# A message-passing kernel on one core: one-hots as the stationary operand of the node sums, and message sums kept in PSUM

## The chip, the core and the metric

The kernel runs on 1 core of a Trainium2 chip. The metric is the time of one execution on the device in microseconds (us). A core has four engines that compute, TensorE (PE), VectorE (DVE), ScalarE (ACT) and GpSimd (POOL), and SyncE (SP), which here only starts DMAs. Each engine takes its instructions in order; they meet at semaphores.

## What is computed

The reference is one layer of a graph network with attention and a mixture of experts. The change lies in its first part, which makes a message for each of 50,000 edges and adds it into the edge's target node:

```python
xn = layernorm(x)                              # 3125 nodes x 256
e = edge_attr @ W_edge + b_edge                # 50000 edges x 128 -> 256
msg = relu(xn[src] + e)
agg = segment_sum(msg, dst, 3125)              # dst is sorted
h = (1 + eps) * xn + agg
h = batchnorm(relu(h @ W1 + b1) @ W2 + b2)
x = x + relu(h) + linear_attention(xn)
x = x + top2_of_8_experts(layernorm(x))
```

All of it is float32, 1e-5 in the norms.

## The kernel before

**Groups.** The edges are cut into 66 groups of 768 = 6 tiles of 128; group 65 has one tile. A group has 3 pairs of tiles, and a pair fills one PSUM bank (banks 2, 3 and 4, each 128x512). Since `dst` is sorted, the targets of a group fit a window of 128 nodes whose start is read from a table; if any group should not fit, further passes (the `If` blocks) run, which these inputs do not need.

**What a group goes through.** SP loads its edge attributes (L428). TensorE transposes them (`transpose_edges`, L439, banks 0 and 1), ScalarE copies them to SBUF (`copy_edges`, L484), TensorE multiplies them with `W_edge` (`embed_edges`, L450) into banks 2 to 4. POOL has gathered the rows `xn[src]` meanwhile, one indirect DMA for each tile (L775), 391 in all, into a ring of six pair buffers `xg`. VectorE adds gather and product (`add_nodes`, L526) into `msg` in SBUF, ScalarE applies relu in place (`relu_messages`, L498). VectorE has made a one-hot matrix of each tile's targets (`mark_from_psum`, L508, or `mark_window`, L502). TensorE multiplies message by one-hot (`aggregate`, L476): the message is the stationary operand in two halves of 128 features, the one-hot the moving one, twelve float32 matmuls for a group, into bank 5. The sums come out with features on partitions, and VectorE adds them to the window of `hT` (`add_window`, L544).

A group's messages and one-hots have two buffers, by `n % 2`. In step `n` of the loop each engine works on a group of its own: TensorE transposes group `n+1`, embeds `n` and aggregates `n-1`; VectorE adds the window of `n-2` and the nodes of `n`. `embed_edges` waits until the sums of the group before have left its bank.

**What else rides in the loop.** Groups 0 to 50 carry the attention's first half, a tile of 125 nodes every two groups: `mix_kv` (L924), `mix_q` (L932) and `mix_context` (L941) on TensorE, their exponentials on ScalarE (L1248 to L1258), and `mix_h` (L1571), `mix_k` (L1584), `mix_q` (L1589) on VectorE. Groups 52 to 64 carry its second half: `attn_den` (L972) and `attn_out` (L983) on TensorE, two reciprocals of 128x224 a group (`attn_inverse`, L1604) and every second group a product (`attn_norm`, L1610) on VectorE. All along, 64 pieces of expert weights are split into a high and a low half: loaded by SP (L569), rounded on ScalarE (`round_high`, L581), subtracted on VectorE (`round_low`, L587), stored by SP (L574, L575). Every sixth group VectorE reads six window starts into registers (`windows_from`, L1615). In steps 51 to 55 SP also loads the raw `x` again into `xs` (L662, ten DMAs), which is needed when the layer's result is added to it (L1743, L1770).

**After the loop** a memset (L1697) raises `edges_done`; then come the two linear layers (L1040 to L1063), the batch norm, the routing and the experts' blocks (L1138 to L1176). Those multiply with operands of type float32r, a rounded high half and a low half, where the loop's matmuls are float32.

The order of the work on each engine is that of the code, written out by hand in one loop for each engine. The body of VectorE's loop reads, cut:

```python
if n >= 2:
    add_window(dve, n - 2, starts[(n - 2) % GT], mixed_by(n + 1), n == 2)
mark_from_psum(dve, n, n % 2)
mix_k(n // 2)
attn_inverse(c, 2 * late)
add_nodes(dve, n, n % 2)
mix_q(n // 2 - 1)
starts = windows_from(n - 1)
round_low(dve, n - 3)
attn_inverse(c, 2 * late + 1)
attn_norm(c)
```

## Time and profile before

| what | value |
|---|---|
| runs, median (lowest to highest) | 1011.75 us (1010.46 to 1012.76), 3 runs |
| the profiled execution | 1009.37 us |
| its span, first to last instruction | 1007.6 us |
| mean granted TensorE clock | 0.967 |
| first gather begins | 43.02 us |
| last gather begins | 543.90 us |
| `edges_done` raised (L1697 begins) | 559.63 us |

Times inside the profile count from the span's start. In a row that begins with a time, the first number is the start and the second the length, both in us; `x3` means three instructions merged into one row, `[2.03 <-DMA ...]` that the engine had been idle for 2.03 us before and what ended the wait. PE is TensorE's matmuls, PEld its weight loads, which run beside them. One float32 matmul of the program appears as two PE instructions, one float32r matmul as one. The length of a matmul in a row holds its way through the array; how fast matmuls follow each other is read from their starts. The same holds for VectorE, where an instruction may start before the row of the one ahead has ended.

### The profile page before, as it was taken

To read this page: it belongs to the slowest core of one execution; us is meant where nothing else is said; L and a number is where in the kernel's file an instruction comes from. 1 tells how busy PE (TensorE), PEld (TensorE's weight loads), DVE (VectorE), ACT (ScalarE), POOL (GpSimd) and SP (SyncE) were. 2 spreads that over 40 slices of the span, in tenths; PEclk is the share of its full clock that TensorE was granted. 3 is DMA by queue.
4 is the path that set the end of the run, shared out by engine and by line. 5 is a ranking of instruction groups with operands and counts; after the bars stand their busy time and mean duration, and the time that the engine had idled before them with its cause. 6 is when DMAs were issued, how large, how long until landed. Compare 5 with 4: busy or idle time off the path is not lost.

```text
span 1007.6 us, 17432 instructions
## 1 busy us (share of the span) xinstructions
PE 926.4 (92%) x6055; PEld 824.6 (82%) x6055; DVE 601.8 (60%) x1098; ACT 538.3 (53%) x1064; POOL 544.6 (54%) x527
## 2 busy tenths in 40 slices
PE   5899999999999999999999975379999999999995
PEld 4677889889888888897888765368999999999994
DVE  5555665565665565568989778835554454555442
ACT  2744545445545455445545564836555666555552
POOL 3277777777777777777774004023444444444433
PEclk8899999999999999999999998589999999999998
DMA  9667888877878878799775105459799789888722
GB/s 247 198 165 231 264 259 266 254 253 251 277 243 260 274 252 262 249 304 324 248 241 184 43 1 182 168 201 384 236 312 308 239 289 301 279 253 301 244 42 28
DMA packets 93173, 234.59 MB, mean 233 GB/s; under 512 B 20425, under 2 KB 37843, under 8 KB 84122
## 3 DMA queue, kind: packets, MB, share of 16 engines
q1 hardware_dynamic: 56694, 116.95, 33.9%
q0 software_dynamic: 29136, 64.72, 26.5%
q10 hardware_dynamic: 7252, 51.75, 12.8%
q8 instruction: 52, 0.85, 0.3%
q14 instruction: 39, 0.32, 0.1%
HBM read 183.81 MB, written 50.23 MB: 232 GB/s over the span
## 4 chain that ended last, share of the span: by engine, by line
PE 59%; POOL 13%; DMA 10%; DVE 8%; issue 7%; ACT 2%; DVEq 0%; POOLq 0%; SPq 0%; ACTq 0%
PE banks L1154 15%; POOL work L775 13%; PE banks L1174 10%; DMA work<-node_table,srcT 8%; PE banks L476 7%; PE banks L450 7%; PE banks L1176 5%; PE banks L924 3%; PE banks L983 2%; PE banks L439 2%; PE banks L1063 2%; PE banks L1051 1%; DVE work L526 1%; PE banks L1138 1%; DMA wts<-in_src 1%
## 5 line engine op out<-in xcount | busy, mean ns | idle before, releaser
L775 POOL DMA_INDIRECT work<-node_table,srcT x391 | 382.9, 979 | 151.6 <-issue 109.8
L498 ACT ACTIVATE work<-work 128x512 f32<-128x512 f32 x195 | 120.9, 630 | 127.0 <-DVE work L526 126.3
L476 PEld LDWEIGHTS banks<-work 128*128 128x128 f32 x1560 | 184.2, 192 | 4.5 <-DVE hT L544 1.1
L476 PE MATMUL banks<-work 128*128 128x128 f32 x1560 | 184.8, 275 | 0.7 <-DVE hT L544 0.7
L450 PE MATMUL banks<-w_edge,eaT 128*128 128x256 f32 x780 | 179.1, 379 | 0.0
L526 DVE TENSOR_TENSOR work<-banks,work 128x512 f32<-128x512 f32 x195 | 128.0, 682 | 69.5 <-DMA work<-node_table,srcT 55.1
L824 POOL DMA_INDIRECT out<-work,row_i x54 | 86.5, 1601 | 141.5 <-ACT work L1444 118.9
L1154 PE MATMUL banks<-xe_hi,wup 128*128 128x256 f32 x864 | 158.8, 285 | 3.8 <-DVE xe_lo L1901 3.8
L450 PEld LDWEIGHTS banks<-w_edge,eaT 128*128 128x128 f32 x780 | 143.1, 190 | 17.0 <-issue 0.2
L1174 PE MATMUL banks<-wdown,hid_hi 128*128 x432 | 155.9, 403 | 0.0
L1909 DVE TENSOR_TENSOR hid_lo<-wts,hid_hi 128x512 fp32r<-128x512 f32 x108 | 72.4, 691 | 134.7 <-ACT hid_hi L1421 134.7
L1154 PEld LDWEIGHTS banks<-xe_hi,wup 128*128 128x128 f32 x864 | 136.1, 194 | 5.5 <-DVE xe_lo L1901 4.3
L1154 PE MATMUL banks<-xe_lo,wup 128*128 128x256 f32 x432 | 123.0, 285 | 0.0
L1176 PE MATMUL banks<-wdown,hid_lo 128*128 x432 | 121.3, 281 | 0.0
L484 ACT COPY eaT<-banks 128x768 f32<-128x768 f32 x65 | 51.9, 799 | 115.8 <-PE banks L439 115.7
L814 POOL DMA_INDIRECT work<-token_table,tok_i x54 | 55.6, 1030 | 98.3 <-DVE tok_i L1885 46.8
L1428 ACT ACTIVATE wts<-banks,b1T 128x256 f32<-128x256 f32 x216 | 90.7, 472 | 27.8 <-PE banks L1154 22.6
L1174 PEld LDWEIGHTS banks<-wdown,hid_hi 128*128 128x128 f32 x432 | 81.2, 188 | 18.9
L1154 PEld LDWEIGHTS banks<-xe_lo,wup 128*128 128x128 f32 x432 | 83.8, 194 | 0.0
L1176 PEld LDWEIGHTS banks<-wdown,hid_lo 128*128 128x128 f32 x432 | 81.8, 189 | 0.0
L1421 ACT CAST hid_hi<-wts 128x512 fp32r<-128x512 f32 x108 | 64.1, 621 | 0.0
L439 PEld LDWEIGHTS banks<-ident,work 128*128 128x128 f32 x391 | 46.2, 141 | 21.0 <-issue 18.2
(258 smaller groups left out, 1199.1 us busy)
## 6 DMA issues: line engine op xcount, KB each, us to landing
wup<-split_table ACTq DMA_DIRECT2D x24, 2048.0 KB, 9.7
work<-in_edge_attr SPq DMA_DIRECT2D x65, 384.0 KB, 5.1
wts<-in_L_ffn_W SPq DMA_DIRECT2D x64, 256.0 KB, 4.6
split_table<-raw_hi SPq DMA_DIRECT2D x64, 256.0 KB, 2.6
split_table<-raw_lo SPq DMA_DIRECT2D x64, 256.0 KB, 4.2
wdown<-split_table SPq DMA_DIRECT2D x8, 2048.0 KB, 9.7
work<-node_table,srcT POOLq DMA_INDIRECT x391, 4.5
wup<-split_table SPq DMA_DIRECT2D x3, 2048.0 KB, 8.2
```

Of the source, the lines that this page charges most:

```text
L439: last = nc.tensor.transpose(bank[j // 3][:, (j % 3) * P:(j % 3 + 1) * P], ea[:, u, j], ident[:])
L450: last = nc.tensor.matmul(b[:, k * DIM:(k + 1) * DIM], eaT[:, u, 2 * q + k], w_edge[:], start=True, stop=True)
L476: last = nc.tensor.matmul(bank[5][:, h * P:(h + 1) * P], msg[:, u, j, h * P:(h + 1) * P], onehot[:, u, j], start=(j == 0), stop=(j == GT - 1))
L498: nc.scalar.activation(msg[:, u, 2 * q:2 * q + 2], msg[:, u, 2 * q:2 * q + 2], ACT.Relu).then_inc(msg_ready, 1)
L526: nc.vector.tensor_tensor(msg[:, u, 2 * q:2 * q + 2], bank[2 + q][:].rearrange("p (k c) -> p k c", k=2), xg[i % RING], ALU.add).then_inc(s ...
L775: pool.indirect_dma_start(out=xg[i % RING][0:rows, j % 2], out_offset=None, in_=node_table, in_offset=bass.IndirectOffsetOnAxis(ap=srcT[0: ...
L824: pool.indirect_dma_start(out=out, out_offset=bass.IndirectOffsetOnAxis(ap=row_i[:, i:i + 1], axis=0), in_=ys[:, i % YS], in_offset=None, ...
L1154: last = nc.tensor.matmul(bank[1 + q][:, (c % 2) * BLOCK:(c % 2 + 1) * BLOCK], w[:, s, cols], x[:, u, k], start=(k == 0 and m == 0), stop= ...
L1174: nc.tensor.matmul(b[:].rearrange("p (s c) -> p s c", s=2), hid_hi[:, u, k, cols], w_pair[:, :, k * DIM:(k + 1) * DIM], start=(k == 0), st ...
L1176: last = nc.tensor.matmul(b[:, 0:DIM], hid_lo[:, u, k, cols], w_set[:, k * DIM:(k + 1) * DIM], start=False, stop=(k == HID_CHUNKS - 1), sk ...
L1428: nc.scalar.activation(hid[:, u, c], bank[1 + q][:, (c % 2) * BLOCK:(c % 2 + 1) * BLOCK], ACT.Gelu, bias=b1T[:, bass.ds(e, 1), c]).then_in ...
L1909: nc.vector.tensor_tensor(hid_lo[:, u, 2 * q:2 * q + 2], hid[:, u, 2 * q:2 * q + 2], hid_hi[:, u, 2 * q:2 * q + 2].bitcast(F32), ALU.subtr ...
```

## The change

Messages are kept as two float32r halves, `msg_hi` and `msg_lo`, and the one-hots are float32r too.

- `add_nodes` writes its sum back into the PSUM bank. ScalarE's relu reads it there and writes `msg_hi` (`high_messages`). A new VectorE instruction for each pair writes `msg_lo`, the relu of the sum less `msg_hi` (`low_messages`, 195 of them and one for the tail). All three stand behind the third sum of the group and behind `round_low`. A bank is free for the next group's product only after its low half.
- `aggregate` takes the one-hot as the stationary operand and the message, 256 wide, as the moving one: twelve float32r matmuls for a group, high and low for each tile. It begins when all low halves are there, and it comes after the attention's matmuls of its step, `attn_out` excepted. The sums now have nodes on partitions: ScalarE copies them to SBUF (`copy_sums`), TensorE transposes them in the next step (`turn_sums`, two transposes), and `add_window` takes them from there.
- On VectorE `add_window` moves behind the one-hot and `mix_k`, and `mix_q` moves ahead of the sums. On ScalarE `round_high` moves ahead of the relus and the copy of the next group's attributes behind the attention's exponentials.
- `msg_hi` and the copied sums lie in the space of `xs`, so the raw `x` is loaded again only after `edges_done`, and ScalarE waits ahead of its loop until the node table has been made (`rows_ready`).

The diff, cut to its core:

```diff
-msg = view(work, 4608, 2, GT, DIM)
-onehot = view(work, 7680, 2, GT, P)
+msg_lo = nc.alloc_sbuf_tensor_at("msg_lo", [P, 2, GT, DIM], F32R, offset=work_offset + 4 * 4608)
+msg_hi = nc.alloc_sbuf_tensor_at("msg_hi", [P, 2, GT, DIM], F32R, offset=xs_offset)
+sums = xs[:, 12]
+onehot = nc.alloc_sbuf_tensor_at("onehot", [P, 2, GT, P], F32R, offset=work_offset + 4 * 7680)
...
+def pair_sum(q):
+    return bank[2 + q][:].rearrange("p (k c) -> p k c", k=2)
...
         if not fresh:
-            pe.wait_ge(sums_done, PAIRS * (n - 1) + q + 1)
+            pe.wait_ge(msg_low, PAIRS * (n - 1) + q + 1)
         b = bank[2 + q]
...
-def aggregate(pe, n, u, fresh=False):
+def aggregate(pe, n, u, fresh=False, tiles=GT):
     if not fresh:
         pe.wait_ge(agg_read, n)
     pe.wait_ge(onehot_ready, n + 1)
+    pe.wait_ge(msg_low, PAIRS * (n + 1))
+    for j in range(tiles):
+        for m in (msg_hi, msg_lo):
+            last = nc.tensor.matmul(bank[5][:, 0:DIM], onehot[:, u, j], m[:, u, j],
+                                    start=(j == 0 and m is msg_hi), stop=(j == tiles - 1 and m is msg_lo))
+    last.then_inc(agg_ready, 1)
+
+def turn_sums(pe, n):
+    pe.wait_ge(sums_copied, n + 1)
     for h in range(HALVES):
-        for j in range(GT):
-            if h == 0 and j % 2 == 0:
-                pe.wait_ge(msg_ready, PAIRS * n + j // 2 + 1)
-            last = nc.tensor.matmul(bank[5][:, h * P:(h + 1) * P], msg[:, u, j, h * P:(h + 1) * P], onehot[:, u, j],
-                                    start=(j == 0), stop=(j == GT - 1))
-    last.then_inc(agg_ready, 1)
+        last = nc.tensor.transpose(bank[5][:, DIM + h * P:DIM + (h + 1) * P], sums[:, h * P:(h + 1) * P], ident[:])
+    last.then_inc(turned, 1)
...
+def copy_sums(act, n):
+    act.wait_ge(agg_ready, n + 1)
+    nc.scalar.copy(sums, bank[5][:, 0:DIM]).then_inc(sums_copied, 1)
...
-def relu_messages(act, n, u):
+def high_messages(act, n, u):
     for q in range(PAIRS):
         act.wait_ge(sums_done, PAIRS * n + q + 1)
-        nc.scalar.activation(msg[:, u, 2 * q:2 * q + 2], msg[:, u, 2 * q:2 * q + 2], ACT.Relu
-                             ).then_inc(msg_ready, 1)
+        nc.scalar.activation(msg_hi[:, u, 2 * q:2 * q + 2], pair_sum(q), ACT.Relu
+                             ).then_inc(msg_high, 1)
+
+def low_messages(dve, n, u, pairs=range(PAIRS)):
+    for q in pairs:
+        dve.wait_ge(msg_high, PAIRS * n + q + 1)
+        nc.vector.scalar_tensor_tensor(out=msg_lo[:, u, 2 * q:2 * q + 2], in0=pair_sum(q), scalar=0.0,
+                                       in1=msg_hi[:, u, 2 * q:2 * q + 2].bitcast(F32), op0=ALU.max, op1=ALU.subtract
+                                       ).then_inc(msg_low, 1)
...
-def add_nodes(dve, n, u):
-    for q in range(PAIRS):
+def add_nodes(dve, n, u, pairs=range(PAIRS)):
+    for q in pairs:
         i = PAIRS * n + q
         dve.wait_ge(e_ready, i + 1)
         dve.wait_ge(xg_in[i % RING], 32 * (i // RING + 1))
-        nc.vector.tensor_tensor(msg[:, u, 2 * q:2 * q + 2],
-                                bank[2 + q][:].rearrange("p (k c) -> p k c", k=2),
-                                xg[i % RING], ALU.add).then_inc(sums_done, 1)
+        nc.vector.tensor_tensor(pair_sum(q), pair_sum(q), xg[i % RING], ALU.add).then_inc(sums_done, 1)
...
 def add_window(dve, n, start, mixed, fresh=False):
-    dve.wait_ge(agg_ready, n + 1)
+    dve.wait_ge(turned, n + 1)
     if not fresh:
         dve.wait_ge(agg_read, n)
     dve.wait_ge(mx_h, mixed)
     w = hT[:, :, bass.ds(start, WINDOW)]
-    nc.vector.tensor_tensor(w, bank[5][:, 0:DIM].rearrange("p (h c) -> p h c", h=HALVES),
+    nc.vector.tensor_tensor(w, bank[5][:, DIM:2 * DIM].rearrange("p (h c) -> p h c", h=HALVES),
                             w, ALU.add).then_inc(agg_read, 1)
...
             store_split(sp, n - STORE_LAG)
         if n >= RAWS + 3:
             load_raw(sp, n - 3)
-        c = n - 2 * TILES - 1
-        if 0 <= c < CHUNKS:
-            for d, s in node_rows(a["x"], xs[:, c * CHUNK_TILES:(c + 1) * CHUNK_TILES], c):
-                sp.dma_start(s, d).then_inc(x_again, 16)
...
     sp.wait_ge(edges_done, 1)
+    for c in range(CHUNKS):
+        for d, s in node_rows(a["x"], xs[:, c * CHUNK_TILES:(c + 1) * CHUNK_TILES], c):
+            sp.dma_start(s, d).then_inc(x_again, 16)
...
     for n in range(GROUPS):
         if n + 1 < GROUPS:
             transpose_group(n + 1)
+        if n >= 2:
+            turn_sums(pe, n - 2)
         if n < GROUPS - 1:
...
-        if n >= 1:
-            aggregate(pe, n - 1, (n - 1) % 2, n == 1)
         if n < 2 * TILES:
             if n % 2 == 0:
...
         if n >= DEN0 and (n - DEN0) % 2 == 0 and (n - DEN0) // 2 < COL_CHUNKS:
             attn_den((n - DEN0) // 2)
+        if n >= 1:
+            aggregate(pe, n - 1, (n - 1) % 2, n == 1)
         if n >= DEN0 + 3 and (n - DEN0 - 3) % 2 == 0:
             attn_out((n - DEN0 - 3) // 2)
-    aggregate_tail(pe, GROUPS - 1, (GROUPS - 1) % 2)
+    turn_sums(pe, GROUPS - 2)
+    aggregate(pe, GROUPS - 1, (GROUPS - 1) % 2, tiles=1)
+    turn_sums(pe, GROUPS - 1)
...
+    act.wait_ge(rows_ready, CHUNKS)
     for n in range(GROUPS):
-        if n + 1 < GROUPS:
-            copy_group(n + 1)
+        if n >= 2:
+            copy_sums(act, n - 2)
         if 1 <= n <= 2 * TILES:
...
+        if n + 1 < GROUPS:
+            copy_group(n + 1)
...
+        if n >= 2:
+            round_high(act, n - 2)
         if n < GROUPS - 1:
-            relu_messages(act, n, n % 2)
+            high_messages(act, n, n % 2)
         else:
...
-        if n >= 2:
-            round_high(act, n - 2)
...
+    for n in range(GROUPS - 2, GROUPS):
+        copy_sums(act, n)
...
             h_group(n + 1)
         last = n == GROUPS - 1
         if n >= 2:
-            add_window(dve, n - 2, starts[(n - 2) % GT], mixed_by(n + 1), n == 2)
+            dve.wait_ge(agg_ready, n - 1)
...
+        if n % 2 == 0 and 2 <= n <= 2 * TILES:
+            mix_q(n // 2 - 1)
         if n == 2 * TILES:
             mask_context()
+        if n >= 2:
+            add_window(dve, n - 2, starts[(n - 2) % GT], mixed_by(n + 1), n == 2)
         c, late = (n - DEN0 - 1) // 2, (n - DEN0 - 1) % 2
         if 0 <= c < COL_CHUNKS and not last:
             attn_inverse(c, 2 * late)
+        if not last:
+            add_nodes(dve, n, n % 2, range(PAIRS - 1))
         if last:
             add_tail(dve, n, n % 2)
         else:
-            add_nodes(dve, n, n % 2)
-        if n % 2 == 0 and 2 <= n <= 2 * TILES:
-            mix_q(n // 2 - 1)
...
+            add_nodes(dve, n, n % 2, (PAIRS - 1,))
         if n >= 1 and (n - 1) % GT == 0:
             starts = windows_from(n - 1)
         if n >= 3:
             round_low(dve, n - 3)
+        if last:
+            low_tail(dve, n, n % 2)
+        else:
+            low_messages(dve, n, n % 2)
```

VectorE, a group in the loop's second half (an even one of groups 52 to 64). The table is the whole of its work; `ISA` is a register instruction of `add_window`. Before:

```order
L544 ISA [waits mx_h,agg_read,agg_ready]
L544 TENSOR_TENSOR hT<-banks,hT 128x2x128
L502 TENSOR_TENSOR work<-iota_f,relT 128x768
L1604 RECIPROCAL wts<-wts 128x224 [waits den_out]
L526 TENSOR_TENSOR work<-banks,work 128x512 [waits xg_in0,e_ready]
L526 TENSOR_TENSOR work<-banks,work 128x512 [waits xg_in1,e_ready]
L526 TENSOR_TENSOR work<-banks,work 128x512 [waits xg_in2,e_ready]
L587 TENSOR_TENSOR raw_lo_52<-wts,raw_hi_49 128x512 [waits split_stored0,raw_high]
L1604 RECIPROCAL wts<-wts 128x224 [waits den_out]
```

The same group in the changed kernel:

```order
L524 TENSOR_TENSOR onehot<-iota_f,relT 128x768 [waits agg_ready]
L562 ISA [waits mx_h,agg_read,turned]
L562 TENSOR_TENSOR hT<-banks,hT 128x2x128
L1632 RECIPROCAL wts<-wts 128x224 [waits den_out]
L548 TENSOR_TENSOR banks<-banks,work 128x512 [waits xg_in0,e_ready]
L548 TENSOR_TENSOR banks<-banks,work 128x512 [waits xg_in1,e_ready]
L548 TENSOR_TENSOR banks<-banks,work 128x512 [waits xg_in2,e_ready]
L605 TENSOR_TENSOR raw_lo_55<-wts,raw_hi_52 128x512 [waits split_stored0,raw_high]
L513 SCALAR_TENSOR_TENSOR msg_lo<-banks,msg_hi 128x512 [waits msg_high] x3
L1632 RECIPROCAL wts<-wts 128x224 [waits den_out]
```

Three instructions of 128x512 are new in front of the second reciprocal; the window's sum now stands behind the one-hot.

TensorE in the same stretch, from the last product of a group to the transposes of the next. Before:

```order
L450 MATMUL banks<-w_edge,eaT 128x256 [waits sums_done]
L450 MATMUL banks<-w_edge,eaT 128x256
L476 MATMUL banks<-work 128x128 [waits msg_ready,onehot_ready,agg_read]
L476 MATMUL banks<-work 128x128
L476 MATMUL banks<-work 128x128 [waits msg_ready]
L476 MATMUL banks<-work 128x128
L476 MATMUL banks<-work 128x128 [waits msg_ready]
L476 MATMUL banks<-work 128x128 x7
L972 MATMUL banks<-qT,ksum_m 128x448 [waits den_out]
L972 MATMUL banks<-qT,ksum_m 128x448
```

In the changed kernel, from the last pair of the node sums to the next group's products (ahead of them stand `attn_den`, L989, and ten more like the first two rows):

```order
L475 MATMUL banks<-msg_hi,onehot 128x256
L475 MATMUL banks<-msg_lo,onehot 128x256
L448 MATMUL banks<-ident,work 128x128 [waits eaT_ready,ea_in1]
L448 MATMUL banks<-ident,work 128x128 x5
L482 MATMUL banks<-ident,xs 128x128 [waits sums_copied]
L482 MATMUL banks<-ident,xs 128x128
L459 MATMUL banks<-w_edge,eaT 128x256 [waits msg_low,eaT_ready]
L459 MATMUL banks<-w_edge,eaT 128x256
L459 MATMUL banks<-w_edge,eaT 128x256 [waits msg_low]
```

The node sums moved behind the attention's matmuls, the two transposes of `turn_sums` (L482) are new behind the next group's own, and the products wait for the low halves where they waited for the sums.

## Rows read from the trace of the kernel before

**Rows 1.** the page: busy time, share of the span and instructions of each engine

```profile
PE 926.4 (92%) x6055; PEld 824.6 (82%) x6055; DVE 601.8 (60%) x1098; ACT 538.3 (53%) x1064; POOL 544.6 (54%) x527
```

**Rows 2.** busy time by stretch (us; granted clock, DMA share, GB/s last)

```profile
100.00:425.00 325.00, 320.13 (x2133) 283.44 (x2132) 193.96 (x322) 165.78 (x320) 247.01 (x256) 1.00 0.81 259
425.00:450.00 25.00, 25.00 (x166) 22.54 (x165) 13.24 (x25) 12.86 (x25) 19.15 (x20) 1.00 1.02 292
450.00:475.00 25.00, 22.73 (x139) 18.66 (x138) 21.19 (x26) 11.91 (x21) 19.51 (x19) 1.00 1.03 323
...
560.00:600.00 40.00, 38.35 (x175) 32.55 (x175) 31.25 (x52) 24.86 (x37) 0.00 (x0) 1.00 0.04 14
```

**Rows 3.** the page: the gathers (busy, mean ns of one | idle before)

```profile
L775 POOL DMA_INDIRECT work<-node_table,srcT x391 | 382.9, 979 | 151.6 <-issue 109.8
```

**Rows 4.** timeline, POOL: first gather, a long one, the last one

```profile
43.02 1.19 POOL L775 DMA_INDIRECT work<-node_table,srcT  x1 [32.69 <-DMA node_table<-work]
...
465.31 1.86 POOL L775 DMA_INDIRECT work<-node_table,srcT  x1 [0.30 <-issue]
...
543.90 0.92 POOL L775 DMA_INDIRECT work<-node_table,srcT  x1 [0.30 <-issue]
```

**Rows 5.** timeline, groups 33 and 34

```profile
308.93 0.82 PE L439 MATMUL banks<-ident,work 128*128 128x128 f32 x6
308.96 0.95 POOL L775 DMA_INDIRECT work<-node_table,srcT  x1 [0.30 <-issue]
...
309.59 2.75 PE L450 MATMUL banks<-w_edge,eaT 128*128 128x256 f32 x12
...
312.18 2.84 PE L476 MATMUL banks<-work 128*128 128x128 f32 x24
...
314.24 0.69 DVE L526 TENSOR_TENSOR work<-banks,work 128x512 f32<-128x512 f32 x1 [2.03 <-DMA work<-node_table,srcT]
```

**Rows 6.** timeline, VectorE, groups 51 to 55

```profile
447.10 0.69 DVE L526 TENSOR_TENSOR work<-banks,work 128x512 f32<-128x512 f32 x1 [2.59 <-DMA work<-node_table,srcT]
...
448.30 0.42 DVE L544 TENSOR_TENSOR hT<-banks,hT 128x256 f32 x1
...
465.27 1.09 DVE L1610 SCALAR_TENSOR_TENSOR wts<-wts,qT 128x896 f32<-128x896 f32 x1
466.27 0.42 DVE L544 TENSOR_TENSOR hT<-banks,hT 128x256 f32 x1
...
479.44 0.69 DVE L587 TENSOR_TENSOR raw_lo<-wts,raw_hi 128x512 fp32r<-128x512 f32 x1 [1.61 <-ACT raw_hi L581]
```

**Rows 7.** timeline, VectorE, groups 56 and 57, and group 61

```profile
482.64 0.42 DVE L544 TENSOR_TENSOR hT<-banks,hT 128x256 f32 x1
...
485.30 1.82 DVE L526 TENSOR_TENSOR work<-banks,work 128x512 f32<-128x512 f32 x3
...
487.04 0.68 DVE L587 TENSOR_TENSOR raw_lo<-wts,raw_hi 128x512 fp32r<-128x512 f32 x1
...
496.63 0.42 DVE L544 TENSOR_TENSOR hT<-banks,hT 128x256 f32 x1
...
528.03 0.76 DVE L587 TENSOR_TENSOR raw_lo<-wts,raw_hi 128x512 fp32r<-128x512 f32 x1 [2.26 <-issue]
```

**Rows 8.** timeline, VectorE: group 65 begins; the loop's last instruction

```profile
552.37 0.36 DVE L544 TENSOR_TENSOR hT<-banks,hT 128x256 f32 x1
...
559.63 0.27 DVE L1697 MEMSET eq<- 128x250 f32 x1
```

**Rows 9.** timeline, TensorE, the expert stage

```profile
801.36 0.40 PE L1154 MATMUL banks<-xe_hi,wup 128*128 128x256 f32 x2
...
801.72 0.40 PE L1154 MATMUL banks<-xe_hi,wup 128*128 128x256 f32 x2
```

**Rows 10.** busy time by stretch, an idle spell of TensorE and what followed

```profile
84.60:86.70 2.10, 0.00 (x0) 0.00 (x0) 1.05 (x3) 0.33 (x1) 1.49 (x3) 1.00 0.63 208
87.00:90.40 3.40, 3.40 (x6) 1.26 (x6) 2.15 (x4) 1.03 (x3) 2.49 (x4) 0.50 0.72 189
```

More of the change, by code:

```diff
@@ L307, in build @@
         sums_done = sem("sums_done")
-        msg_ready = sem("msg_ready")
+        msg_high = sem("msg_high")
+        msg_low = sem("msg_low")
+        sums_copied = sem("sums_copied")
+        turned = sem("turned")
         onehot_ready = sem("onehot_ready")
@@ L455, in embed_tail @@
             pe.wait_ge(eaT_ready, n + 1)
-            pe.wait_ge(sums_done, PAIRS * n)
+            pe.wait_ge(msg_low, PAIRS * n)
             nc.tensor.matmul(bank[2][:, 0:DIM], eaT[:, u, 0], w_edge[:], start=True, stop=True).then_inc(e_ready, PAIRS)
-        def aggregate_tail(pe, n, u):
-            pe.wait_ge(agg_read, n)
-            pe.wait_ge(onehot_ready, n + 1)
-            pe.wait_ge(msg_ready, PAIRS * (n + 1))
-            for h in range(HALVES):
-                last = nc.tensor.matmul(bank[5][:, h * P:(h + 1) * P], msg[:, u, 0, h * P:(h + 1) * P], onehot[:, u, 0],
-                                        start=True, stop=True)
-            last.then_inc(agg_ready, 1)
-        def aggregate(pe, n, u, fresh=False):
+        def aggregate(pe, n, u, fresh=False, tiles=GT):
             if not fresh:
@@ L518, in add_tail @@
             dve.wait_ge(xg_in[i % RING], 32 * (i // RING) + 16)
[L519 to L522 removed]
+            nc.vector.tensor_tensor(bank[2][:, 0:DIM], bank[2][:, 0:DIM], xg[i % RING][:, 0], ALU.add).then_inc(sums_done, PAIRS)
+        def add_nodes(dve, n, u, pairs=range(PAIRS)):
+            for q in pairs:
                 i = PAIRS * n + q
```

23 lines of the change are left out of this document (14 added, 9 removed).

## The prediction

> **What bounds the kernel now.** The page's busy shares [rows 1] name TensorE, at 92%, but a share of busy time does not say what sets the pace. The changed code lies in the edge loop, from the first gather at 43.02 us to the memset at 559.63 us [rows 4, 8], more than half of the span. So I read the loop's stretches next [rows 2]: TensorE is busy for 320 of 325 us there, VectorE for 194, and POOL for 247. POOL looks idle for a quarter, yet its own rows say otherwise: a gather takes 0.95 us and the next one begins 0.30 us later [rows 5], and of the 151.6 us that POOL stood idle ahead of its gathers, 32.7 are the wait for the first one [rows 3, 4]. That leaves 118.9 us for 390 gathers, 0.30 us each. **POOL never waits in the loop**: from first start to last start it takes 500.9 us, 1.284 us a gather, 7.7 us a group, and in the middle of the loop VectorE waits for a gather to land [rows 5]. POOL sets the pace there, and TensorE, busy as it is, only keeps up.
>
> The end is different. The last gather begins at 543.90 us but the loop ends 15.7 us later [rows 4, 8]. In groups 52 to 64 VectorE carries two reciprocals a group: it is busy for 21.2 of 25 us [rows 2]. One pair of groups there runs without a stall, from 482.64 to 496.63 us [rows 7]: 13.99 us, 7.00 a group. The stretch as a whole takes 86.1 us for groups 54 to 64 [rows 6, 8], 7.83 a group, so VectorE has 0.83 us a group to spare.
>
> **TensorE: lighter, and off the path.** The twelve float32 matmuls of a group's node sums take 2.84 us from the first one's start to the last one's end [rows 5]. The twelve product instructions ahead of them begin 2.59 us earlier and move as much, so I take 2.6 us for the old node sums. The new ones are twelve float32r matmuls of 256 columns. Such matmuls run in the expert stage: three of them begin every 0.36 us [rows 9], 0.12 us each, so 1.44 us. Two transposes come on top: six begin in 0.66 us [rows 5], 0.11 each, 0.22. TensorE loses 0.9 us of work a group. Price on the path: nothing, since POOL sets the pace up to group 51 and VectorE from there on. Bound from the other side: if a float32r matmul with one-hots stationary cost twice as much (0.24 us; the products' twelve float32 instructions of that width take 2.59 us, 0.22 each [rows 5]), that gain would turn into a loss of 0.5 us a group, a rival below.
>
> **VectorE: three more instructions a group.** No row shows a low half. The nearest is the sum itself, with the same shape, one operand in PSUM and one in SBUF: three follow each other in 1.74 us (485.30 to 487.04, [rows 7]), 0.58 each. I take that: 1.74 us a group. Lower end: 0.565, since the three last 1.82 in all and one 0.69; upper end 0.69, the full length of one [rows 5, 7]. The sum in place in PSUM I cost at nothing more; at the upper end it pays 0.1 us as well.
>
> *Groups 0 to 51.* VectorE is busy for 193.96 of 325 us, in which 256 gathers, 42.7 groups, pass: 4.5 us a group [rows 2]. With 2.1 us more (three of 0.69) it is 6.6 of 7.7; ScalarE, with 165.78 us or 3.9 a group, gains a copy of 0.4. The chain through the engines must fit too. Count from the landing of a group's last gather: third sum 0.6, `round_low` 0.6, lows 1.74, so the banks are free at 1.8, 2.4 and 2.9 us. ScalarE's relus (0.63 each) run beside `round_low` and the earlier lows. TensorE's products of the next group begin at 1.8 and end at 4.7; VectorE's one-hot, `mix_k` or `mix_q`, and the window end by 5.2, two sums by 6.4, and the third then waits for its gather at 7.7. One microsecond is left. The new copy of the sums (0.4 us on ScalarE), the two transposes and the wait of `add_window` for them end by 2.4 us, ahead of their use. Price: nothing, and no gain either, because POOL stays the pacer. `mix_q`, `round_high` and `copy_group` change places under the same cover.
>
> *Does the low half hold up POOL?* Some gathers are long: the one at 465.31 us takes 1.86 instead of 0.95 us, and beside it VectorE runs `attn_norm`, two operands in SBUF [rows 4, 6]. All lengths beyond 0.95 together make 382.9 − 391 × 0.95 = 11.5 us [rows 3]. The low half has one operand in PSUM, as the sums have; I cost it at nothing. The other bound: the loop has some 110 instructions with both operands in SBUF (64 `round_low`, 25 `mix_h`, 15 one-hots of L502, 7 products), 0.1 us of long gathers each, and 156 lows up to group 51 would add 16 us. The Trainium skill (SBUF — State Buffer, "Who interferes with whom") has it that an instruction of VectorE contends with one of GpSimd that reads SBUF when both its inputs lie in SBUF, and with one input there it doesn't. By that rule the price is nothing too, and the sum stays as it is; the long gather beside `attn_norm` agrees.
>
> *Groups 52 and 53.* The reload of `x`, ten DMAs, leaves a stretch in which the DMA queues are full (share 1.02 and 1.03, [rows 2]). Group 51's last gather should land some 5.3 us after its issue, as in [rows 5], near 445.0 us and not at 447.1 [rows 6]. That gains 2.1 us and the three lows take 1.74: group 52 begins near 448, where it begins now (448.30). Two groups at 8.74 us, and 0.8 for a gather still to land, end at 466.3; now 466.27. Zero; without the relief, +2.
>
> *Groups 54 to 64.* Here the lows meet no idle time. 7.00 + 1.74 = 8.74 us a group, eleven groups 96.1, less 0.5 because one more even group than odd ones lacks the product: 95.6. Twice, in groups 55 and 61, VectorE also stands for register reads: waits of 1.61 and 2.26 us [rows 6, 7], some 4 us in all, hidden now. Sum 99.6 against 86.1: **+13.5 us**. TensorE needs less than now, POOL 7.7, so neither is above VectorE's 9.1.
>
> *The end.* Now 7.26 us from group 65's first instruction to the memset [rows 8]. In its place: window 0.6, node sums 1.6, copy 0.45, transposes 0.35, window 0.5, the last tile's sums 0.4, copy, transposes and window again 1.3, `round_low` 0.6: 5.9. **−1.3 us.**
>
> *After the loop.* SP issues ten DMAs of 3.2 MB in all behind `edges_done`. At the 292 GB/s of [rows 2] that is 11 us; between 560 and 600 us the DMA share is 0.04, and `x` is first added behind the batch norm that follows. Nothing; uncovered, it would be the 11 us. ScalarE's new wait is for the node table, which the first gather at 43.02 needs too, in memory already, ahead of any sum. Nothing.
>
> **Sum:** 13.5 − 1.3 = +12.2 us. On the profiled execution, 1009.37 (span 1007.6 and 1.8 around it), that gives 1021.6. The median of the runs, 1011.75, lies 2.4 above that execution; on it, **1024 us**.
>
> **Rivals.**
> 1. *Faster: the lows vanish in waits and POOL paces the loop to its end.* For it: VectorE idles for 3 to 4 of each 25 us in that stretch, and TensorE is relieved. Against it: 7.00 + 1.74 is above POOL's 7.7; the point from which it decides is a low half of 0.23 us. Then the last sums come some 5.3 us behind 543.90, at 549.2, the chain from there 6 us: the loop ends near 555, −4.5 us: 1007.
> 2. *The middle falls off POOL's pace.* The wait of the products for the low halves, the copy and the turn lengthen the chain by more than the microsecond left, or the lows hold up the gathers (the 16 us above). Each 0.1 us over 7.7 costs 5 us in 50 groups; at 8.0 us the time is 1039.
> 3. *Float32r runs at 0.24 us here.* TensorE, busy for 7.5 of 7.6 us a group in the middle [rows 2], would need 0.5 more and fall behind POOL by 0.4 at most: up to +20 on top, 1034 to 1044.
> 4. *The change doesn't reach the pace at all*, because VectorE's stalls at 470 to 550 us (DMA and ScalarE) go with the reload: half of the 13.5 remains, 1017.
> 5. *TensorE's clock falls.* With TensorE idle for 2.1 us from 84.6, the granted clock stands at 0.50 (1.2 GHz) from 87.0 to 90.4 us [rows 10]. In the changed loop it idles for one to two microseconds a group. One such dip costs 1.7 us of matmul time, which the new idle time covers; only if it came in every group would TensorE be the bound, at +20 us or more. The Trainium skill (TensorE: Matmul & The Clock Gate, "What's actually happening") says that the throttled state is the default and activity releases it; by that rule this change, which takes work from TensorE, would bring the slow clock in, and the row at 87.0 agrees. The other waits of TensorE show none: the clock is 1.00 all through 100 to 475 us [rows 2].
>
> **How the numbers follow.** Forecast 0.56 (1019 to 1031: below, stalls of VectorE that the reload caused; above, lows at 0.69, sums 0.1 dearer and no relief), rival 1 0.17, of which 0.03 so mild that no change shows, rival 2 0.10, rival 3 0.04, rival 4 0.09, of which 0.04 within no change, rival 5 0.04. A measurement of this kernel can tell a change from none at about 0.2%, 2 us. Faster 0.14, same 0.03 + 0.04 = 0.07, slower 0.79. Forecast and rival 4 alone hold 0.65, so the range has to take in rivals 1 and 3 and the near half of rival 2: 1007 to 1036. It leaves out rival 5, the far half of rival 2 and the upper half of rival 3, 0.11. The likeliest case's own range is the 1019 to 1031 above.
>
> **What would show it.** Right: gathers still every 1.28 us up to group 50, low halves near 0.58 us apart, VectorE without idle time from 455 us on with 17.5 us for a pair of groups, POOL then waiting for VectorE's sums, the memset near 572 us, nothing new behind it. Wrong: idle rows of VectorE in front of the first reciprocal or of the sums in that stretch (then it isn't the bound), POOL waiting before group 45 (rival 2), a granted clock of 0.50 inside the loop, or a wait for `x` after the batch norm.

## The result and the profile after

The changed kernel takes 1023.57 us (median of 4 runs, 1019.12 to 1025.40) against 1012.25 us beside it (4 runs): a ratio of 1.0101, 95% interval [1.0057, 1.0146]. The forecast was 1024. Its profiled execution took 1022.1 us with a span of 1020.4, 12.8 us above that of before.

The page of the changed kernel, with the engines' shares and three groups (`add_nodes` is L548 now, `low_messages` L513, the gathers L792):

```profile
PE 890.2 (87%) x5405; PEld 769.5 (75%) x5405; DVE 711.2 (70%) x1294; ACT 551.1 (54%) x1130; POOL 551.2 (54%) x527
...
L792 POOL DMA_INDIRECT work<-node_table,srcT x391 | 385.3, 985 | 155.9 <-issue 103.0
...
L548 DVE TENSOR_TENSOR banks<-banks,work 128x512 f32<-128x512 f32 x195 | 129.8, 695 | 55.4 <-DMA work<-node_table,srcT 46.8
...
L513 DVE SCALAR_TENSOR_TENSOR msg_lo<-banks,msg_hi 128x512 fp32r<-128x512 f32 x195 | 122.3, 684 | 2.2 <-issue 2.2
```

TensorE gave up 36 us of busy time, VectorE took on 109. The gathers are 2.4 us longer in all than in [rows 3]: the low halves hold them up hardly or not at all. By stretch (columns as in [rows 2]):

```profile
100.00:425.00 325.00, 292.60 (x1702) 246.09 (x1702) 262.71 (x448) 172.94 (x362) 247.08 (x256) 0.96 0.81 259
...
475.00:500.00 25.00, 21.66 (x113) 16.54 (x112) 24.96 (x33) 13.50 (x26) 19.15 (x19) 1.00 0.72 233
500.00:525.00 25.00, 21.56 (x103) 16.19 (x103) 24.93 (x33) 11.21 (x21) 17.33 (x17) 0.93 0.71 231
```

From 100 to 425 us POOL starts as many gathers as before (256), although VectorE has 69 us more to do there. From 475 us on VectorE has no idle time left (24.96 of 25), and POOL falls behind it. POOL's timeline (the first row is the first gather of group 52):

```profile
441.33 0.95 POOL L792 DMA_INDIRECT work<-node_table,srcT  x1 [0.30 <-issue]
...
507.00 0.94 POOL L792 DMA_INDIRECT work<-node_table,srcT  x1 [1.45 <-DVE banks L548]
...
550.52 0.91 POOL L792 DMA_INDIRECT work<-node_table,srcT  x1 [0.59 <-DVE banks L548]
```

The last gather begins at 550.52 and not at 543.90 [rows 4], because its buffer waits for a sum. The first gather of group 52 begins 0.2 us later than in the kernel before:

```profile
441.12 0.95 POOL L775 DMA_INDIRECT work<-node_table,srcT  x1 [0.30 <-issue]
```

VectorE's timeline of the changed kernel, from the last sum of group 51 on:

```profile
445.71 0.70 DVE L548 TENSOR_TENSOR banks<-banks,work 128x512 f32<-128x512 f32 x1 [1.37 <-DMA work<-node_table,srcT]
...
448.99 0.96 DVE L524 TENSOR_TENSOR onehot<-iota_f,relT 128x768 fp32r<-128x768 f32 x1
...
451.54 1.55 DVE L1632 RECIPROCAL wts<-wts 128x224 f32<-128x224 f32 x1 [1.13 <-ACT wts L1296]
...
467.99 0.95 DVE L524 TENSOR_TENSOR onehot<-iota_f,relT 128x768 fp32r<-128x768 f32 x1
...
478.88 1.87 DVE L548 TENSOR_TENSOR banks<-banks,work 128x512 f32<-128x512 f32 x3
480.75 0.69 DVE L605 TENSOR_TENSOR raw_lo<-wts,raw_hi 128x512 fp32r<-128x512 f32 x1
...
521.04 0.95 DVE L524 TENSOR_TENSOR onehot<-iota_f,relT 128x768 fp32r<-128x768 f32 x1
...
523.70 1.87 DVE L548 TENSOR_TENSOR banks<-banks,work 128x512 f32<-128x512 f32 x3
525.47 0.69 DVE L605 TENSOR_TENSOR raw_lo<-wts,raw_hi 128x512 fp32r<-128x512 f32 x1
526.07 1.88 DVE L513 SCALAR_TENSOR_TENSOR msg_lo<-banks,msg_hi 128x512 fp32r<-128x512 f32 x3
527.87 1.55 DVE L1632 RECIPROCAL wts<-wts 128x224 f32<-128x224 f32 x1
...
538.69 0.95 DVE L524 TENSOR_TENSOR onehot<-iota_f,relT 128x768 fp32r<-128x768 f32 x1
...
564.62 0.19 DVE L534 TENSOR_SCALAR onehot<-iota_f,relT 128x128 fp32r<-128x128 f32 x1
...
571.03 0.27 DVE L1734 MEMSET eq<- 128x250 f32 x1
```

Three sums take 1.77 us (523.70 to 525.47), three low halves 1.80 (526.07 to 527.87). Group 52 begins at 448.99, group 54 at 467.99, a pair of groups takes 17.65 us (521.04 to 538.69), group 65 begins at 564.62, and the loop ends at 571.03. Against [rows 6, 8] the 12.8 us of span divide so:

| piece | before | after | difference | forecast |
|---|---|---|---|---|
| to the start of group 54 | 466.27 | 467.99 | +1.7 | 0 |
| groups 54 to 64 | 86.10 | 96.63 | +10.5 | +13.5 |
| group 65 to the memset | 7.26 | 6.41 | −0.85 | −1.3 |
| from the memset to the end | 448.0 | 449.4 | +1.4 | 0 |

The last line comes from one place, to 0.1 us: the first layer's first eight matmuls. TensorE of the kernel before, then of the changed one:

```profile
559.95 3.27 PE L1040 MATMUL banks<-hT,w 128*128 128x448 f32 x8 [1.54 <-DVE eq L1697]
```

```profile
571.36 4.79 PE L1062 MATMUL banks<-hT,w 128*128 128x448 f32 x8 [1.54 <-DVE eq L1734]
```

They are the same matmuls behind the same wait, 1.5 us longer.

### The profile page after: what moved, and what is told of

It is laid out like the page before. It is cut to its first block, busy times and chain, and to the rows that moved or that the text cites. A ratio compares the mean times of both kernels' runs of the same rounds, so it can differ in the third digit from the quotient of the medians.

```text
span 1020.4 us, 16444 instructions
## 1 busy us (share of the span) xinstructions
PE 890.2 (87%) x5405; PEld 769.5 (75%) x5405; DVE 711.2 (70%) x1294; ACT 551.1 (54%) x1130; POOL 551.2 (54%) x527
## 4 chain that ended last, share of the span: by engine, by line
PE 44%; DVE 18%; POOL 14%; DMA 11%; issue 9%; DVEq 2%; ACT 1%; POOLq 0%; SPq 0%; ACTq 0%
PE banks L1176 15%; POOL work L792 14%; PE banks L1196 10%; DMA work<-node_table,srcT 9%; PE banks L1198 5%; PE banks L459 4%; DVE banks L548 4%; DVE msg_lo L513 3%; DVE wts L1632 2%; PE banks L1085 2%; DVEq L1643 2%; PE banks L1073 1%; PE banks L475 1%; PE banks L1160 1%; DVE raw_lo L605 1%
## 5 line engine op out<-in xcount | busy, mean ns | idle before, releaser
L792 POOL DMA_INDIRECT work<-node_table,srcT x391 | 385.3, 985 | 155.9 <-issue 103.0
L507 ACT ACTIVATE msg_hi<-banks 128x512 fp32r<-128x512 f32 x195 | 116.3, 598 | 189.3 <-DVE banks L548 188.3
L459 PE MATMUL banks<-w_edge,eaT 128*128 128x256 f32 x780 | 195.9, 404 | 21.6 <-DVE msg_lo L513 21.6
L459 PEld LDWEIGHTS banks<-w_edge,eaT 128*128 128x128 f32 x780 | 153.4, 204 | 47.1 <-issue 24.3
L841 POOL DMA_INDIRECT out<-work,row_i x54 | 90.0, 1666 | 152.9 <-DMA out<-work,row_i 96.0
L548 DVE TENSOR_TENSOR banks<-banks,work 128x512 f32<-128x512 f32 x195 | 129.8, 695 | 55.4 <-DMA work<-node_table,srcT 46.8
L513 DVE SCALAR_TENSOR_TENSOR msg_lo<-banks,msg_hi 128x512 fp32r<-128x512 f32 x195 | 122.3, 684 | 2.2 <-issue 2.2
L475 PE MATMUL banks<-msg_hi,onehot 128*128 128x256 f32 x391 | 112.3, 323 | 12.9 <-DVE hT L562 12.9
L475 PE MATMUL banks<-msg_lo,onehot 128*128 128x256 f32 x391 | 97.3, 285 | 0.0
L475 PEld LDWEIGHTS banks<-msg_hi,onehot 128*128 128x128 f32 x391 | 74.9, 192 | 23.0 <-DVE hT L562 16.1
L475 PEld LDWEIGHTS banks<-msg_lo,onehot 128*128 128x128 f32 x391 | 75.2, 192 | 7.1 <-issue 7.0
```

The source lines that it names most:

```text
L459: last = nc.tensor.matmul(b[:, k * DIM:(k + 1) * DIM], eaT[:, u, 2 * q + k], w_edge[:], start=True, stop=True)
L475: last = nc.tensor.matmul(bank[5][:, 0:DIM], onehot[:, u, j], m[:, u, j], start=(j == 0 and m is msg_hi), stop=(j == tiles - 1 and m is ms ...
L507: nc.scalar.activation(msg_hi[:, u, 2 * q:2 * q + 2], pair_sum(q), ACT.Relu).then_inc(msg_high, 1)
L513: nc.vector.scalar_tensor_tensor(out=msg_lo[:, u, 2 * q:2 * q + 2], in0=pair_sum(q), scalar=0.0, in1=msg_hi[:, u, 2 * q:2 * q + 2].bitcast ...
L548: nc.vector.tensor_tensor(pair_sum(q), pair_sum(q), xg[i % RING], ALU.add).then_inc(sums_done, 1)
L792: pool.indirect_dma_start(out=xg[i % RING][0:rows, j % 2], out_offset=None, in_=node_table, in_offset=bass.IndirectOffsetOnAxis(ap=srcT[0: ...
```

## The experiments

Theory A is the forecast's: VectorE bounds groups 54 to 64, POOL everything before. Theory B is that the sums in place and the new order cost the time. Times are medians; each ratio is to runs of the kernel before on the same chip, whose median was 1012.25 to 1013.42 us from one series to the next, so that times of different series compare to about 1 us. The end of a loop (its memset) is from one execution and differs by 3 to 5 us between executions of one loop: r8 has the change's loop and ends it at 573.93 (571.03), r11 that of r10 (563.26 and 558.67).

| run | what | time us | ratio [95%] | memset at |
|---|---|---|---|---|
| r1 | no low halves in 52–64 | 1008.67 | 0.9944 [0.9924, 0.9964] | 557.32 |
| r2 | no low halves in 0–51 | 1026.12 | 1.0114 [1.0083, 1.0145] | 573.63 |
| r3 | before, x loaded late | 1011.46 | 0.9985 [0.9968, 1.0003] | 560.70 |
| r4 | whole float32 messages | 1019.20 | 1.0040 [1.0020, 1.0059] | 568.60 |
| r5 | late: two pairs whole | 1016.59 | 1.0030 [1.0012, 1.0049] | 564.79 |
| r6 | short reciprocals | 1017.93 | 1.0033 [1.0013, 1.0053] | 557.04 |
| r7 | lows twice in 2–51 | 1038.31 | 1.0245 [1.0215, 1.0274] | 587.57 |
| r8 | idle matmuls at the end | 1024.19 | 1.0101 [1.0072, 1.0131] | 573.93 |
| r9 | lows between the sums | 1033.37 | 1.0195 [1.0174, 1.0217] | 581.75 |
| r10 | 1/d on ScalarE | 1012.10 | 0.9988 [0.9972, 1.0003] | 558.67 |
| r11 | r10 with idle matmuls | 1010.74 | 0.9978 [0.9965, 0.9992] | 563.26 |
| r12 | before, 1/d on ScalarE | 1012.43 | 0.9992 [0.9975, 1.0008] | 562.29 |

**Where do the low halves cost? (r1, r2)**

```diff
-    low_messages(dve, n, n % 2)
+    if not no_low(n):      # r1: 52 <= n < 65; r2: n < 52
+        low_messages(dve, n, n % 2)
...
+    halves = (msg_hi,) if no_low(n) else (msg_hi, msg_lo)
```

> In groups 52 to 64 the low halves are left out, on VectorE and in the node sums (there the sums are made of the high halves alone); groups 0 to 51 are those of the change. Theory A (the forecast's: VectorE bounds groups 54 to 64 with its three lows, POOL's gathers pace everything before): VectorE falls from 8.8 to 7.0 us a group, below POOL's 7.7; the memset behind the loop comes at 555 to 558 us instead of 571.0, the time is 1007 to 1011 us. Theory B (the sums in place in PSUM and the new order of the instructions cost the time, not the lows as work of VectorE): a gain of 5 us at most, 1018 us or more. Theory C (TensorE's clock and the moved load of x): 1021 us or more.

> The other half: the low halves are left out in groups 0 to 51, on VectorE and in the node sums, and kept in 52 to 64. Theory A: nothing, because the lows lie in VectorE's waits for the gathers there: memset at 569 to 572 us, 1021 to 1026 us. If the lows lengthened the chain between the engines in the middle or held up the gathers, each 0.1 us a group would come back as 5 us: 1018 us or less, and the first gather of group 52 before 439 us (441.33 in the change).

Without the 39 late ones the time is 1008.67 us, 15 below the change; without the 156 early ones it stays the change's (the intervals overlap), and the first gather of group 52 begins at 441.95 us, no earlier. B and C fall as accounts of the loss, and the lows up to group 51 are covered. r1 also takes half of the late node sums from TensorE, so it does not tell the two engines apart; r6, below, does.

**How much cover is there? (r7)**

```diff
+    if isinstance(n, int) and 2 <= n < 52:
+        nc.vector.scalar_tensor_tensor(out=spare[:, u, 2 * q:2 * q + 2], in0=pair_sum(q), ...)
     nc.vector.scalar_tensor_tensor(out=msg_lo[:, u, 2 * q:2 * q + 2], in0=pair_sum(q), ...)
```

> The change with every low half of groups 2 to 51 computed twice (the first time into spare space that nothing reads): three more VectorE instructions a group, 1.8 us. Theory A, which leaves one microsecond of cover in a group of the middle: the cover is used up, the groups take 8.0 to 8.6 us instead of 7.7, POOL waits for VectorE's sums, first gather of group 52 at 456 to 485 us instead of 441.3, 1038 to 1068 us. If VectorE's waits for the gathers were real slack of any size: no change, 1021 to 1026 us.

POOL now waits for VectorE's sums, as said, but the loss is smaller. POOL's timeline, first gather of group 52:

```profile
451.09 0.94 POOL L796 DMA_INDIRECT work<-node_table,srcT  x1 [1.56 <-DVE banks L552]
```

It begins 9.8 us later than the change's 441.33, 0.20 us a group in 50 groups, where 1.8 us were added: some 1.6 us of cover, not one, and a time at the foot of the range. The stretch shows the new bound, VectorE busy for 320.61 of 325 us:

```profile
100.00:425.00 325.00, 300.20 (x1636) 220.32 (x1636) 320.61 (x556) 168.64 (x350) 247.14 (x250) 1.00 0.78 249
```

**VectorE's work, or the lows' place? (r6, r9)**

```diff
+    d = d[:, 0:1] if c < COL_CHUNKS - 1 else d
     nc.vector.reciprocal(d, d).then_inc(den_inv, 1)
```

> The change with all its low halves; instead, the reciprocals of groups 52 to 64 work on one column in place of 224 (the rest of the denominators stays uninverted). Theory A: it is VectorE's work that counts, whichever instruction carries it: 8.8 less 2.7 is 6.1 us a group, POOL paces to the end, memset at 555 to 558 us, 1007 to 1011 us. Theory B (the lows hurt by their place between the third sum and the next products): the loop is as long as the change's or a few us shorter, 1018 us or more.

The loop ends at 557.04, in the range of A, with all lows in place: it is VectorE's load that counts. The time misses the range, for a reason behind the loop: in the expert stage the chain waits for weights here. That the routing, which is made from these values, brings this about is likely and not shown. The chain has four such loads, which that of r1 lacks:

```profile
708.44 14.15 DMA wdown<-split_table
723.65 10.82 DMA wdown<-split_table
735.48 13.27 DMA wdown<-split_table
749.76 15.46 DMA wdown<-split_table
```

So this run's time says nothing; its loop does.

```diff
     add_nodes(dve, n, n % 2, range(PAIRS - 1))
...
+    low_messages(dve, n, n % 2, range(PAIRS - 1))
     add_nodes(dve, n, n % 2, (PAIRS - 1,))
...
-    low_messages(dve, n, n % 2)
+    low_messages(dve, n, n % 2, (PAIRS - 1,))
```

> The change with another place for the low halves: those of pairs 0 and 1 stand in front of the third sum, the last one behind round_low as before. Same work. Theory A: in groups 54 to 64 VectorE has the same instructions without idle time, in the middle the gathers pace: no change, 1020 to 1027 us, 8.8 us a group late. Theory B (the place behind the third sum is what costs): the late groups shorten by 0.5 us or more, 1018 us or less. Theory D (in front of the third sum a low half waits for ScalarE's relu and holds the third sum back): the late groups lengthen, 1027 us or more.

My expectation failed, and D's holds: 10 us slower than the change. Part is what D says. VectorE's timeline of r9:

```profile
513.12 1.26 DVE L548 TENSOR_TENSOR banks<-banks,work 128x512 f32<-128x512 f32 x2
514.46 1.29 DVE L513 SCALAR_TENSOR_TENSOR msg_lo<-banks,msg_hi 128x512 fp32r<-128x512 f32 x2
515.66 0.69 DVE L548 TENSOR_TENSOR banks<-banks,work 128x512 f32<-128x512 f32 x1
516.26 0.68 DVE L605 TENSOR_TENSOR raw_lo<-wts,raw_hi 128x512 fp32r<-128x512 f32 x1
517.02 0.69 DVE L513 SCALAR_TENSOR_TENSOR msg_lo<-banks,msg_hi 128x512 fp32r<-128x512 f32 x1
```

Two sums take 1.34 us to the next start instead of 1.2, `round_low` 0.76 instead of 0.6: VectorE waits twice a group for a relu, 0.3 us, some 4 us in groups 52 to 64. Another part is the register reads of `windows_from`. VectorE's waits in 455 to 556 us:

```profile
DVE raw_lo L605 <- issue: 3.4, 2, 2.0
DVE wts L1632 <- ACT wts L1296: 0.3, 1, 0.3
```

`round_low` behind the two reads stands for 3.4 us; in the change it does not stand at all (478.88 and 480.75 above), and the same list of the changed kernel is empty. Of the 10.7 us between the two memsets the other 3.2 have come about by the first sum of group 52 (456.23 and 453.01). They too are a low half that waits, in group 51, for relus which ScalarE has behind a copy that waits for TensorE:

```profile
449.97 1.29 DVE L513 SCALAR_TENSOR_TENSOR msg_lo<-banks,msg_hi 128x512 fp32r<-128x512 f32 x2 [3.49 <-ACT msg_hi L507]
```

The three parts add up to the 10.7 us, to 0.1 or 0.2. "All three behind the third sum" is thus no detail.

**Does the moved load of x matter? (r3)**

```diff
-    c = n - 2 * TILES - 1
-    if 0 <= c < CHUNKS:
...
     sp.wait_ge(edges_done, 1)
+    for c in range(CHUNKS):
...
```

> The kernel before with one part of the change alone: the raw x is loaded again behind the loop instead of in groups 51 to 55. Theory A: the gather of group 51 lands some 2 us earlier, TensorE then holds the late groups at 7.8 to 7.9 us, and nothing behind the loop waits for x: memset 0 to 3 us earlier than 559.63, time 0 to 3 us below the kernel before. Rival (the moved load costs behind the loop, by contention with the linear layers or because the first sum with x waits): slower by 2 us or more, with a wait for the load in front of the first sum with x.

No difference that can be measured, and no wait for x behind the loop. The memset, at 560.70 us, comes no earlier than 559.63, which theory A had expected: the gather of group 51 lands hardly earlier. VectorE's timeline of r3:

```profile
446.60 0.69 DVE L526 TENSOR_TENSOR work<-banks,work 128x512 f32<-128x512 f32 x1 [2.72 <-DMA work<-node_table,srcT]
```

That is 0.5 us ahead of the 447.10 of [rows 6].

**What is float32r worth? (r4, r5)**

```diff
-    for m in (msg_hi, msg_lo):
+    for m in (msg_hi,):        # float32, as the one-hots; no low halves
```

> One-hots stationary and sums in place in PSUM as in the change, but messages and one-hots whole float32, six float32 matmuls a group, no low halves at all (the result is the reference's). Theory A: VectorE is back at 7.0 us a group, and TensorE carries 2.6 us of node sums again and 0.22 of transposes on top: 7.8 to 8.05 us a group in 54 to 64, at most 0.1 over POOL in the middle. Memset at 558 to 563 us, 1010 to 1016 us. Theory B: the loss stays, 1019 us or more.

Above the range of A and at the foot of B's, though no low half is left: that does not speak for B, for TensorE now takes VectorE's place. TensorE is busy for 322.49 of 325 us in the middle and the first gather of group 52 comes at 444.71, 3.4 us late; in 500 to 525 us it is busy throughout:

```profile
500.00:525.00 25.00, 25.00 (x118) 19.99 (x117) 21.52 (x27) 13.74 (x25) 19.05 (x20) 1.00 0.80 244
```

So with the one-hots stationary and float32 throughout, TensorE bounds the late groups. Float32r relieves it of that; in the changed kernel, where VectorE is the bound, nothing waits for the relief, as the forecast said.

```diff
+    def whole(n, q):
+        return isinstance(n, int) and 52 <= n < GROUPS - 1 and q in (0, 1)
...
+    if whole(n, j // 2):
+        nc.tensor.matmul(bank[5][:, 0:DIM], onehot[:, u, j].bitcast(F32), msg_whole[:, u, j], ...)
```

> The change, but in groups 52 to 64 the messages of pairs 0 and 1 stay whole float32 (one float32 matmul a tile, no low half); pair 2 keeps its halves. The result is the reference's. Theory A: VectorE falls to 8.83 - 2 x 0.60 = 7.6 us a group; TensorE carries 0.4 us more a pair, some 7.9 us by the 8.31 of the kernel with all messages whole; so 7.7 to 7.95 us a group, memset at 557 to 561 us, 1009 to 1014 us. Theory B: 1018 us or more.

Better than the change, but 3 us above the range. VectorE's timeline of r5 (L623 is `round_low`, L1656 the product):

```profile
467.23 1.09 DVE L1656 SCALAR_TENSOR_TENSOR wts<-wts,qT 128x896 f32<-128x896 f32 x1
...
481.77 0.69 DVE L623 TENSOR_TENSOR raw_lo<-wts,raw_hi 128x512 fp32r<-128x512 f32 x1 [1.80 <-issue]
...
484.55 1.09 DVE L1656 SCALAR_TENSOR_TENSOR wts<-wts,qT 128x896 f32<-128x896 f32 x1
```

A pair takes 17.3 us with the read of group 55 in it, 15.6 without. The reads are back, and I had left them out.

**A version that beats both? (r8, r10, r11, r12)**

```diff
+    keep_busy(3, 3)            # r11: 2, 2, 2, 7
     turn_sums(pe, GROUPS - 2)
+    keep_busy(3, 5)
     aggregate(pe, GROUPS - 1, (GROUPS - 1) % 2, tiles=1)
+    keep_busy(3, 3)
     turn_sums(pe, GROUPS - 1)
+    keep_busy(3, 12)
```

> The change with 23 idle matmuls of 128 columns on TensorE into a free bank, between the last node sums, the last transposes and the first linear layer. Theory A: the granted clock stays at 1.00 behind the loop, the first eight matmuls of the first layer take 3.3 us and not 4.8: 1.5 us less behind the memset, 1020 to 1024 us. If the idle time ahead of them isn't what lets the clock fall: the eight take 4.8 us again. If the idle matmuls hold up the real ones: the memset comes later than 571.0.

The eight matmuls take 3.17 us, but begin 1.29 us behind the memset instead of 0.33, held up by the idle ones: a gain of 1.6 and a loss of 1.0. So it is TensorE's idle time ahead of them that made the eight slow; the time is not better. That the change brings this on is not shown. In r12, below, which is the kernel before but for the reciprocals, TensorE ends the loop with the instructions of before at the same distances, and the eight are slow all the same:

```profile
562.61 4.97 PE L1040 MATMUL banks<-hT,w 128*128 128x448 f32 x8 [1.54 <-DVE eq L1700]
```

```diff
-    nc.scalar.activation(dinv[:, c % 2, h], bank[6 + h][:, 0:COLS], ACT.Identity, bias=tiny[:]).then_inc(den_out, 1)
+    nc.scalar.activation(dinv[:, c % 2, h], bank[6 + h][:, 0:COLS], ACT.Ln, bias=tiny[:]).then_inc(den_out, 1)
...
+    nc.scalar.activation(dinv[:, c % 2], dinv[:, c % 2], ACT.Exp, scale=-1.0).then_inc(den_inv, PIECES)
...
-    attn_inverse(c, 2 * late)
...
-    attn_inverse(c, 2 * late + 1)
```

> The change, all low halves kept, with the attention's reciprocals taken from VectorE: ScalarE makes 1/d as exp(-ln d), a logarithm in place of the copy out of PSUM and one exponential of 128x896 for each column block (each with a load of its table, 1.28 us in the changed kernel's profile). Theory A: VectorE falls to 5.9 us a group late, ScalarE rises by 1.0 + 2 x 1.28 us in two groups and has them idle, POOL paces to the end: memset at 555 to 559 us, 1007 to 1011 us, below the kernel before. If ScalarE's table loads stand ahead of the relus on the path: up to 2.6 us in two groups back, 1012 to 1020 us. Theory B: 1018 us or more.

> The same, with 13 idle matmuls on TensorE around the last node sums (2, 2, 2 and 7, short enough to end before the real ones are due; r8 had too many at the end). Theory A: the first layer's first eight matmuls take 3.2 us at a granted clock of 1.00 and not 5 or 6, without a later start: 1.5 to 2.5 us below r10, 1005 to 1009 us.

> The kernel before with the same move of the reciprocals to ScalarE and nothing of the change. Theory A: TensorE bounds its groups 54 to 64 at 7.8 us, VectorE had 0.8 us to spare, so its relief buys at most the distance to POOL's 7.7: memset 556 to 560 us, 1008 to 1013 us, 0 to 3 us under the kernel before. If VectorE was its bound after all: memset at 553 to 556 us.

With the reciprocals on ScalarE the changed kernel takes 1012.10 us, 11 below the change: A holds for the loop, which ends at 558.67, while the time is 1 us above A's range. The gain stops short of r1's. One reason is that VectorE now waits for ScalarE in some groups, 4.2 us in all between 455 and 556 us; what part of the difference that is was not tried. ScalarE's timeline in r10 (L1301 the exponential, L507 the relus), and VectorE's row behind them:

```profile
504.57 0.80 ACT L489 COPY eaT<-banks 128x768 f32<-128x768 f32 x1 [2.42 <-PE banks L448]
505.38 1.28 ACT L1301 ACT_TABLE_LOAD   x1
506.68 0.95 ACT L1301 ACTIVATE wts<-wts 128x896 f32<-128x896 f32 x1
507.53 1.14 ACT L1306 ACTIVATE qT<-banks,cvec 128x448 f32<-128x448 f32 x2
508.57 0.61 ACT L599 CAST raw_hi<-wts 128x512 fp32r<-128x512 f32 x1
509.07 1.58 ACT L507 ACTIVATE msg_hi<-banks 128x512 fp32r<-128x512 f32 x3
...
509.71 1.88 DVE L513 SCALAR_TENSOR_TENSOR msg_lo<-banks,msg_hi 128x512 fp32r<-128x512 f32 x3 [1.04 <-ACT msg_hi L507]
```

r11 keeps the clock up without a delay (TensorE's timelines of r10, then r11):

```profile
558.99 4.74 PE L1062 MATMUL banks<-hT,w 128*128 128x448 f32 x8 [1.54 <-DVE eq L1737]
```

```profile
563.58 3.27 PE L1066 MATMUL banks<-hT,w 128*128 128x448 f32 x8
```

At 0.9978 [0.9965, 0.9992] it is the only version that leaves nothing out and lies clear below the kernel before, by 0.2%. It misses its range of 1005 to 1009 us, and against r10 alone its 1.4 us are not clear. The move of the reciprocals without the change (r12) gives nothing measurable, and its memset comes later than either expectation (562.29): its TensorE is busy for all 25 us of 500 to 525. So the change pays, if at all, only together with a relief of VectorE, and little: the intervals of r11 and r12 overlap.

## Why the prediction was right, and where it was not

**What bounds what.** The prediction was right here. POOL paces up to group 51 (first gather of group 52 at 441.33; before 441.12), VectorE behind it without idle time. TensorE's relief bought nothing, as priced; its float32r matmuls follow each other every 0.12 us. r2 shows the first half, r1, r6 and r10 the second.

**The low half.** Forecast 0.58 us, measured 0.60; the sum in place 0.59 against 0.58. They do not hold up the gathers, which are 2.4 us longer in all and not 16. That agrees with the Trainium skill (SBUF — State Buffer, "Who interferes with whom"), by which a VectorE instruction with at most one input in SBUF, outside the two-port modes, does not contend with GpSimd.

**Groups 54 to 64: +10.5 for +13.5.** The term that failed is "Twice, in groups 55 and 61, VectorE also stands for register reads … some 4 us in all". In the changed kernel's profiled execution they cost nothing. In three runs with the same late loop they cost 1.0 us (r8), 2.8 (r2) and 3.3 (r7), so what was wrong is that the sum took them as certain. The rest was 95.6 forecast, 96.6 measured (a pair 17.65 for 17.48).

**Groups 52 and 53: +1.7 for 0.** "That gains 2.1 us" was too much: in the changed kernel the last sum of group 51 comes at 445.71, 1.4 us ahead of 447.10, in r3 0.5. So group 52 begins 0.7 us later; and in it VectorE waits 1.13 us for the denominators.

**The end: −0.85 for −1.3.** The order was right, the wait for copy and transposes longer (and the prediction's eight terms add to 5.8, not 5.9).

**After the loop: +1.4 for nothing.** The load of x was indeed covered. Rival 5's mechanism came, where I had not looked for it. The sign of it that the prediction names, a granted clock of 0.50 inside the loop, came as well, nine times between 100 and 560 us. Each of the seven times up to 440 us lies beside a register read for which VectorE stood 1.9 to 2.9 us. It costs nothing there, as priced: POOL starts as many gathers as before, and in the late groups VectorE works on. By stretch, inside the loop and behind it:

```profile
505.00:510.00 5.00, 5.00 (x18) 3.17 (x18) 5.00 (x8) 2.05 (x4) 2.94 (x4) 0.66 0.39 127
...
570.00:575.00 5.00, 3.64 (x6) 1.85 (x7) 3.79 (x5) 1.26 (x2) 0.00 (x0) 0.66 0.44 135
```

Behind the loop the first layer's matmuls are on the path. r8 and r11 show that by taking it away; r12 shows that it can come without the change, so a part of the 1.4 us may be chance.

The sum came out within a microsecond, 11.4 at the memset for 12.2, and 12.8 with the clock; and that is partly luck: +1.7, +1.4 and 0.5 of the end that were missing stand against 3.0 too many. Of the rivals, 1 falls (0.60 is far above 0.23), 2 falls with 1.6 us of cover (r7), 3 by the 0.12 us, 4 because no half of the term went away.

## What to carry to other kernels

Price added instructions stage by stage: here the same low half costs nothing 156 times and its full 0.6 us a further 33 times, and only rows of the stage tell which. On a saturated engine look also at where the waits stand in its order: one that is released just in time can cost more than its own length, since it can also uncover what the engine's queue was hiding (r9: 0.3 us a group, and 3.4 us of register reads).
